# Block loads turned by VectorE, second-layer key heads projected once, and own order tables for the first and last sequences

## The chip, the cores and the metric

The kernel runs on one core of a Trainium2 chip. A core has TensorE (PE in the profile; its weight loads are PEld), VectorE (DVE), ScalarE (ACT), GpSimd (POOL), SyncE (SP), which issues all DMA here, and 16 DMA engines. The metric is the device time of one execution in microseconds. Before the change it is 1343.81 us, the median of 3 runs (1342.85 to 1343.94).

## The reference

Sixteen sequences of 128 tokens, 256 features wide, go through two decoder layers in float32. Each line below is followed by a layer norm of the sum.

```python
x = LN(x + self_attention0(x))            # 16 heads of 16, causal, with biases
x = LN(x + attention(x, ctx, ctx))        # 16 heads of 16, causal, no weights
x = LN(x + moe_attention(x))              # 16 experts' q/k/v/o of width 128, routed per token
x = LN(x + grouped_attention1(x))         # 16 query heads of 16, but 4 key and value heads
x = LN(x + linear_attention(x, ctx))      # relu features of width 64
x = LN(x + swiglu_ffn(x))                 # 704 wide, 8 low-rank experts, 2 per token
```

The fourth one matters here: `q = (x @ Wq).reshape(b, t, 4, 4, 16)`, `k = (x @ Wk).reshape(b, t, 4, 16)`, so four query heads share one key head.

## The kernel before

One sequence is one turn of five stages. A is the first two attentions (`A ..0` and `A ..1`), M the expert attention, C the context side of the fifth, B the fourth and fifth on the sequence's side, F the feed-forward part. The weights stay in on-chip memory. Every engine runs its own list of steps, written out by hand in a string: `ORDER_PE`, `ORDER_ACT`, `ORDER_DVE`, `ORDER_POOL`, `ORDER_SP`. An entry `M6 e.1` means step `e`, part 1, of stage M, for the sequence whose number is the period's less 6; digits after `@` are the PSUM banks that a PE step writes. `periods` runs the whole list once for each period from -2 to 23 and leaves out entries whose sequence does not exist. So five to six sequences are under way in the middle, and in the first and last periods the same order runs with holes. An engine's order is fixed: a step that waits holds everything behind it. Steps wait for each other through semaphores, and a PE step that opens a bank waits until its last content was read (`opened`).

The steps that the text names:

- `A xT0`, `A cT` (PE, lines 427 to 433): two 128x128 transposes each of the loaded x and context, through PSUM; ACT copies them to `A.xT` and to one of three `C.cxT`. `A q`, `A k`, `A v` project; `A.xT` is overwritten by the keys. `A sc0`, `A sc1` are the scores, `A mk` and `A mx` (DVE) mask them and take the maximum, `A ex` (ACT) are sixteen exponentials, `A rr` (DVE) inverts the sums, `A tp` (DVE, line 1071) turns the probabilities in two groups of five block transposes, `A rT`, `A pv`, `A on`, `A pj`, `A y`, `A nm` weight the values, project, add and normalize. `A oT` turns the second attention's result back.
- `M wb`, `M wx`, `M e` (line 568) are the experts' projections, 64 matmuls of 384 columns as 8 parts; `M o` (line 596) the output in 4 parts; `M y` and `M nm` the sum and the norm, with POOL's `M n` between.
- `B xT`, `B q`, `B k` (line 439), `B v`, `B sc` and on are the fourth attention; `B k` projects 256 columns in which each of the 4 key heads stands four times. `B xT4`, `B q4`, `B fq`, `B nd`, `B o4`, `B oT`, `B pj4`, `B y4`, `B nm4` are the fifth.
- `C k`, `C v`, `C fk`, `C kv` (line 626) prepare its context side; `F xT`, `F r`, `F rT`, `F b.0` to `b.5` (line 725), `F l` (735), `F d` (745, 748) and `F z` (752) are the feed-forward part, `F y` and `F nm` its sum and norm.
- SP: `moe_weights` and `context_weights` are issued first, then its table; `A lx` and `A lc` load x and context of the next sequence, and `late_weights` follows the second context.

Of the kernel before, what the change touches and what calls it, by code (L numbers as in the profile page):

```python
# [39 lines left out]

ORDER_PE = """
M6 e.1 | M6 e.2 | M6 e.3 | M6 e.4 | B7 rT@7 | B7 pv@5 | M6 e.5 | B7 pj@5 | M6 e.6 | M6 e.7 | A5 rT@5 | A5 pv0@4
B7 xT4@3 | M6 qkT@6 | A5 pj@1 | B7 q4@7 | M6 s@0 | B7 fq@4367 | C6 k@2 | M6 pT@3 | A5 xT@0 | B7 nd@5 | M6 ao@6
A5 sc1@0347 | C6 v@1 | B7 oT@5 | M6 o.0@0 | B7 pj4@3 | M6 o.1 | M6 o.2 | M6 o.3 | F7 xT@7 | C6 fk@3426 | F7 r@51
F7 b.0@2 | F7 b.1@6 | F7 b.2@7 | B6 xT@0 | C6 kv@4 | B6 q@6 | B6 v@3 | A5 pv1@2 | B6 k@5 | A5 oT@7 | A4 xT0@0
A4 cT@2 | F7 rT@6 | A4 q@0 | F7 b.3@2 | F7 l.0@1 | F7 l.1@3 | F7 l.2@4 | B6 sc@5716 | A4 v@4 | M5 xT@0 | F7 l.3@5
M5 lg@4 | F7 b.4@3 | A4 k@7 | F7 l.4@1 | F7 d.0@04 | F7 d.1 | F7 d.2 | M5 wT@3 | F7 b.5@5 | F7 l.5@2 | M5 wb@7361
F7 d.3 | F7 d.4 | F7 d.5 | A4 sc0@2735 | M5 e.0@0 | F7 z
"""
# [7 lines left out]
ORDER_DVE = """
A5 mk1.1 | A5 mx1.1 | A5 mk1.2 | A5 mx1.2 | M6 rs | A5 mk1.3 | B7 y4 | C6 v | A5 mx1.3 | B7 nm4 | M6 y | A5 tp1.0
M6 nm | F7 lg | A5 tp1.1 | F7 rt | B6 va | A5 rr1 | C6 kb | F7 xm | A5 y1 | F7 l.0 | F7 l.1 | F7 l.2 | A5 nm1
B6 mk.0 | A4 va | B6 mx.0 | B6 mk.1 | B6 mk.2 | M5 rt | F7 l.3 | B6 mk.3 | F7 l.4 | B6 mx.1 | F7 l.5 | B6 mx.2 | F7 z  # L60
B6 mx.3 | A4 mk0.0 | A4 mx0.0 | A4 mk0.1 | A4 mk0.2 | A4 mx0.1 | A4 mk0.3 | A4 mx0.2 | A4 mx0.3 | B6 rr | B6 tp.0
B6 tp.1 | F7 y | A4 rr0 | B6 on | A4 tp0.0 | B6 y3 | A4 tp0.1 | B6 nm3 | F7 nm | A4 on | A4 y0 | M5 mx | A4 nm0
B6 o4 | A4 mk1.0 | A4 mx1.0
"""
# [10 lines left out]
def periods(table):  # L75

    steps = [step.strip().partition("@")[0].split() for step in table.replace("\n", "|").split("|") if step.strip()]
    for t in range(-2, SEQS + 8):
        for stage, step in steps:
            turn = t - int(stage[1:])  # L80
            if 0 <= turn < SEQS:
                name, _, part = step.partition(".")
                yield stage[0], turn, f"{stage[0]} {name}", [int(part)] if part else []
# [1293 lines left out]
```

## Time and profile before

| | |
|---|---|
| median of 3 runs | 1343.81 us |
| profiled execution | 1341.93 us, span 1340.1 us |
| PE busy | 1233.7 us, 92% |
| DVE, ACT, POOL busy | 980.2, 722.9, 457.7 us |
| length of a repeat in the middle | 75.60 us |
| PE idle in the first 168 us / in the last 101 us | 60.8 us / 30.0 us |
| granted PE clock | 0.957 on the mean; half from about 23 to 67 us, in short stretches up to about 160 us, and from about 1280 to 1316 us |

The span is counted from the first instruction to the last. "Busy" of PE holds overlapping of neighbouring matmuls. Where the clock is half, a PE instruction takes about twice the time.

### The profile page before, as it was taken

The page shows a single profiled execution, that of the slowest core. Times are in us where ns is not written, and L with a number is a line of the kernel's source. Part 1 is how long each engine was busy: PE and PEld are TensorE (multiplying, and loading weights), DVE is VectorE, ACT ScalarE, POOL GpSimd, SP SyncE. Part 2 cuts the span into 40 slices and gives each one's busy share as a digit, 9 for nine tenths or more (in the row PEclk, how much of TensorE's full clock was granted, in tenths as well). Part 3 has the DMA queues.
Part 4 walks back from the last instruction along what each step waited for, and adds up shares of the span by engine and source line. Part 5 has one row for each costly group of instructions (what it writes and reads, how often), then busy time and mean ns, then how long its engine had stood idle before and what let it go on. Part 6 is the DMA issues. An engine that isn't in the chain of part 4 may idle for free.

```text
span 1340.1 us, 26218 instructions
## 1 busy us (share of the span) xinstructions
PE 1233.7 (92%) x9562; PEld 962.5 (72%) x9562; DVE 980.2 (73%) x2199; ACT 722.9 (54%) x2607; POOL 457.7 (34%) x581
## 2 busy tenths in 40 slices
...
DMA packets 19151, 23.81 MB, mean 18 GB/s; under 512 B 4816, under 2 KB 16848, under 8 KB 19024
## 3 DMA queue, kind: packets, MB, share of 16 engines
...
## 4 chain that ended last, share of the span: by engine, by line
PE 81%; DVE 6%; issue 2%; ACT 2%; POOL 0%; DVEq 0%; ACTq 0%
PE ps L568 24%; PE ps L596 8%; PE ps L439 7%; PE ps L445 7%; PE ps L735 6%; PE ps L455 4%; PE ps L725 4%; PE ps L465 4%; DVE probsT L1071 4%; PE ps L745 3%; PE ps L433 3%; PE ps L748 3%; PE ps L686 2%; PE ps L626 2%; PE ps L556 1%
## 5 line engine op out<-in xcount | busy, mean ns | idle before, releaser
L568 PE MATMUL ps<-wmoe,m_wx 128*128 128x384 f32 x1024 | 345.3, 491 | 1.2 <-DVE f_rmT L1247 1.1
L568 PEld LDWEIGHTS ps<-wmoe,m_wx 128*128 128x128 f32 x1024 | 193.2, 191 | 129.6 <-issue 7.5
L1071 DVE STREAM_TRANSPOSE probsT<-a_probs 32x512 f32<-32x512 f32 x320 | 224.4, 701 | 7.1 <-ACT a_probs L819 2.4
L988 POOL TENSOR_TENSOR m_wx<-m_wbc,m_xT 128x512 f32<-128x512 f32 x128 | 161.8, 1268 | 188.5 <-PE ps L568 135.9
L819 ACT ACTIVATE a_probs<-a_probs,a_nmax 128x128 f32<-128x128 f32 x512 | 197.5, 391 | 16.5 <-DVE a_nmax L1059 16.3
L1010 POOL TENSOR_TENSOR f_gu<-f_gu 128x384 f32<-128x384 f32 x96 | 94.0, 1000 | 118.8 <-ACT f_gu L909 118.8
L963 POOL TENSOR_TENSOR a_ve<-a_mv,eps 128x1 f32<-128x1 f32 x32 | 6.1, 191 | 324.6 <-DVE a_mv L1045 324.6
L596 PE MATMUL ps<-wmo,m_wbc 128*128 128x256 f32 x512 | 115.7, 379 | 0.5 <-POOL m_wbc L995 0.5
L1071 DVE STREAM_TRANSPOSE probsT<-b_probs 32x512 f32<-32x512 f32 x160 | 112.3, 702 | 2.4
L1053 DVE TENSOR_TENSOR a_probs<-ps,mask 128x512 f32<-128x512 f32 x128 | 86.1, 683 | 27.6 <-PE ps L455 27.0
L596 PEld LDWEIGHTS ps<-wmo,m_wbc 128*128 128x128 f32 x512 | 96.1, 190 | 13.2 <-POOL m_wbc L995 0.7
L995 POOL TENSOR_TENSOR m_wbc<-m_wbc,m_aoT 128x512 f32<-128x512 f32 x64 | 79.4, 1269 | 71.9 <-ACT m_aoT L812 71.9
L819 ACT ACTIVATE b_probs<-b_probs,b_nmax 128x128 f32<-128x128 f32 x256 | 99.1, 389 | 0.8 <-DVE b_nmax L1059 0.5
L725 PE MATMUL ps<-f_xT,wgu 128*128 128x128 f32 (+1 forms) x768 | 98.3, 278 | 0.0
L819 ACT ACTIVATION_READ_ACCUMULATOR a_probs<-a_probs,a_nmax 128x1 f32 x512 | 97.7, 191 | 0.0
L735 PE MATMUL ps<-f_rm,wb 128*128 128x256 f32 (+1 forms) x384 | 93.7, 380 | 3.4 <-DVE f_rm L1233 2.0
L725 PEld LDWEIGHTS ps<-f_xT,wgu 128*128 128x128 f32 (+1 forms) x768 | 89.6, 184 | 3.1 <-issue 3.0
L1059 DVE TENSOR_REDUCE a_nmax<-a_probs 128x4 f32<-128x512 f32 x128 | 85.8, 681 | 2.2
L1241 DVE TENSOR_TENSOR f_gu<-ps,f_gu 128x512 f32<-128x512 f32 x96 | 65.9, 687 | 27.7 <-PE ps L735 21.4
L848 ACT ACTIVATE m_qkv<-ps 128x128 f32<-128x128 f32 x16 | 4.4, 278 | 147.0 <-PE ps L568 147.0
L735 PEld LDWEIGHTS ps<-f_rm,wb 128*128 128x128 f32 (+1 forms) x384 | 65.5, 181 | 12.7 <-DVE f_rm L1233 2.5
L745 PE MATMUL ps<-f_gu,wad 128*128 128x256 f32 x192 | 60.6, 397 | 1.0 <-POOL f_gu L1010 0.9
...
## 6 DMA issues: line engine op xcount, KB each, us to landing
...
a_xin<-in_x SPq DMA_DIRECT2D x16, 128.0 KB, 2.1
a_cx<-in_ctx SPq DMA_DIRECT2D x16, 128.0 KB, 2.0
...
out<-f_res SPq DMA_DIRECT2D x16, 128.0 KB, 1.7
...
```

The source lines that it names most:

```text
L439: mm = nc.tensor.matmul(b[:, m * P:(m + 1) * P], w[:, c, o + m * P:o + (m + 1) * P], src[:, c, :], start=(c == 0), stop=(c == KC - 1))
L445: mm = nc.tensor.matmul(b[:, 0:n], src[:, c, :], w(c), start=(c == 0), stop=(c == KC - 1))
L568: mm = nc.tensor.matmul(b[:, 0:3 * H0], M.wx[:, n % RING, j * P:(j + 1) * P], wmoe[:, c, G * g + j, :], start=(n == 0 and j == 0), stop=(n ...
L596: mm = nc.tensor.matmul(b[:, 0:D], M.wbc[:, g, j * P:(j + 1) * P], wmo[:, G * g + j, :], start=(g == 0 and j == 0), stop=(g == G - 1 and j ...
L725: mm = nc.tensor.matmul(b[0:w, m * P:(m + 1) * P], wgu[:, c, o:o + w], F.xT[:, c, :], start=(c == 0), stop=(c == KC - 1))
L735: mm = nc.tensor.matmul(b[0:w, m * 2 * P:(m + 1) * 2 * P], wb[:, o:o + w], xam[:, m, :, :], start=True, stop=True)
L745: mm = nc.tensor.matmul(ha[:, 0:2 * P], wad[0:w, f, :], g3(f)[:, 1:3, :], start=(f == 0), stop=(f == FC - 1))
L819: a = nc.scalar.activation(p, p, ACT.Exp, bias=S.nmax[:, 4 * j + n:4 * j + n + 1], accum_out=S.rsum[:, h:h + 1])
L988: nc.gpsimd.tensor_tensor(M.wx[:, n % RING, :].rearrange("p (j t) -> p j t", j=G), M.wbc[:, g, :].rearrange("p (j t) -> p j t", j=G), M.xT ...
L1010: nc.gpsimd.tensor_tensor(g3(f), g3(f), u3(f), ALU.mult).then_inc(F.h_sb, 1)
L1053: nc.vector.tensor_tensor(S.probs[:, j, :].rearrange("p (h k) -> p h k", h=4), bank(step, j)[:, :].rearrange("p (h k) -> p h k", h=4), mas ...
L1071: v = nc.vector.transpose(probsT[cols, :, :].rearrange("p g (h q) -> p (g h) q", q=P)[:, :, rows], S.probs[rows, :, :].rearrange("p g (h k ...
```

## The change

1. x and context of a sequence are loaded a second time in a block layout: four DMAs each, `A.xq` and `A.cq`, in pieces of 32 numbers, such that a 32x32 block transpose of the whole tile by DVE gives the turned x and context. The steps `A xt` and `A ct` on DVE take the place of `A xT0` and `A cT` on PE and of two copies on ACT. The plain loads remain.
2. The second layer's keys are projected once per key head (128 columns instead of 256). For this the query and key columns and the output's rows are loaded in another order, in 12 and 4 DMAs.
3. The order tables get a head (up to the seventh period, written out by sequence number), a middle for 12 periods, and a tail. Banks are now looked up per sequence. The middle's order changes too, and the inverse sums of A and M signal by semaphores of their own.

```diff
+FROM, TO = 7, 19
+HEAD_PE = """
+A0 q@2 | A0 k@7 | A0 v@1 | A0 sc0@5317 | A0 rT@7 | A0 pv0@4 | A0 pj@5 | A0 xT@1 | A0 sc1@1056 | A0 pv1@1 | A0 oT@3
+A1 v@6 | A1 q@1 | A1 k@5 | M0 xT@3 | M0 lg@5 | M0 wT@0 | M0 wb@2061 | A1 sc0@7325 | M0 e.0@4 | M0 e.1 | M0 e.2
+M0 e.3 | M0 e.4 | M0 e.5 | M0 e.6 | A1 rT@0 | A1 pv0@1 | M0 e.7 | A1 pj@5 | M0 qkT@2 | M0 s@2 | C0 k@7 | M0 pT@5
+M0 ao@0 | A1 xT@6 | A1 sc1@1024 | M0 o.0@3 | M0 o.1 | M0 o.2 | M0 o.3 | C0 v@5 | C0 fk@4165 | B0 xT@7 | B0 q@7
...
 ORDER_PE = """
...
+M6 pT@7 | A5 xT@2 | B7 nd@4 | M6 ao@3 | A5 sc1@5721 | C6 v@3 | B7 oT@4 | M6 o.0@0 | M6 o.1 | B7 pj4@7 | M6 o.2
+M6 o.3 | F7 xT@5 | C6 fk@2314 | F7 r@50 | C6 kv@2 | B6 xT@4 | F7 b.0@7 | F7 b.1@1 | F7 b.2@3 | B6 q@7 | B6 v@4
+A5 pv1@1 | B6 k@5 | A5 oT@1 | F7 rT@6 | F7 b.3@5 | A4 q@2 | F7 l.0@4 | F7 l.1@6 | F7 l.2@1 | B6 sc@7403 | A4 v@6
+M5 xT@1 | F7 b.4@7 | M5 lg@2 | F7 l.3@6 | A4 k@1 | F7 l.4@2 | F7 d.0@40 | F7 d.1 | F7 d.2 | M5 wT@1 | F7 b.5@6
+F7 l.5@3 | M5 wb@7152 | F7 d.3 | F7 d.4 | F7 d.5 | A4 sc0@7361 | M5 e.0@4 | M5 e.1 | M5 e.2 | M5 e.3 | B6 rT@6
+M5 e.4 | B6 pv@1 | M5 e.5 | A4 rT@7 | B6 pj@2 | M5 e.6 | M5 e.7 | A4 pv0@1 | B6 xT4@3 | M5 qkT@6 | A4 pj@1 | B6 q4@4
+M5 s@7 | F7 z | B6 fq@3421 | C5 k@6
+"""
+TAIL_PE = """
...
+M13 o.2 | M13 o.3 | C13 fk@2650 | F12 xT@4 | F12 b.0@7 | F12 b.1@5 | F12 b.2@1 | F12 r@64 | B13 xT@6 | B13 q@6
...
+B14 pj4@6 | M15 o.2 | M15 o.3 | F14 xT@2 | C15 kv@6 | F14 r@50 | B15 xT@7 | B15 q@5 | B15 v@2 | B15 k@7 | F14 rT@4
+F14 b.0@1 | F14 b.1@4 | F14 l.0@5 | B15 sc@7203 | F14 b.2@4 | F14 l.1@5 | F14 l.2@1 | F14 l.3@4 | F14 l.4@5
...
+TAIL_ACT = """
...
+C15 fr.2 | C15 fr.3 | F14 xc | F14 rx | B15 xc | B15 qs | B15 k | F14 rc | F14 b.0 | F14 b.1 | F14 s.0 | F14 b.2
+B15 ex.0 | B15 ex.1 | B15 ex.2 | B15 ex.3 | F14 s.1 | F14 b.3 | F14 s.2 | B15 rc | F14 b.4 | F14 b.5 | F14 s.3
...
+HEAD_DVE = """
+A0 xt | A0 va | A0 mk0.0 | A0 mx0.0 | A0 mk0.1 | A0 mx0.1 | A0 mk0.2 | A0 mk0.3 | A0 ct | A0 mx0.2 | A0 mx0.3 | A1 xt
+A1 ct | A0 rr0 | A0 tp0.0 | A0 tp0.1 | A0 on | A0 y0 | A0 nm0 | A0 mk1.0 | A0 mx1.0 | A0 mk1.1 | A0 mx1.1 | A0 mk1.2
...
 ORDER_DVE = """
...
+B7 o4 | A5 mk1.0 | A5 mx1.0 | A5 mk1.1 | A5 mx1.1 | A5 mk1.2 | A5 mk1.3 | A5 mx1.2 | A5 mx1.3 | B7 y4 | B7 nm4 | C6 v
+M6 rs | M6 y | A5 tp1.0 | M6 nm | F7 lg | A5 tp1.1 | F7 rt | C6 kb | A5 rr1 | B6 va | F7 xm | A5 y1 | F7 l.0 | F7 l.1
...
+B6 rr | B6 tp.0 | B6 tp.1 | A3 xt | A3 ct | A4 rr0 | B6 on | A4 tp0.0 | B6 y3 | A4 tp0.1 | B6 nm3 | A4 on | A4 y0
+M5 mx | A4 nm0 | F7 y | F7 nm
...
+HEAD_SP = """
+A0 lq | A0 lc | A1 lq | A0 lx | A1 lc | A2 lq | A1 lx | A2 lc | A3 lq | A2 lx | C0 lm | C1 lm | A3 lc | C2 lm
...
 ORDER_SP = """
-F6 st | A2 lx | C4 lm | A1 lc
+A3 lq | A4 lx | A3 lc | F7 st | C4 lm
...
+        def quadrants(t, i):
+
+            return seq(t, i).rearrange("(a j) (c b n) -> b j c a n", a=G, b=G, n=32)
...
+                def a_quadrants():
+                    if A.turn:
+                        sp.wait_ge(A.xT0_sb, nth(A.xT0_sb, 0))
+                        for b in range(G):
+                            load(blocks(A.xq, b), quadrants(x, A.turn)[b, :, :, :, :], A.xq_ld)
+                        sp.wait_ge(A.cT_sb, nth(A.cT_sb, 0))
+                        for b in range(G):
+                            load(blocks(A.cq, b), quadrants(ctx_in, A.turn)[b, :, :, :, :], A.cq_ld)
...
                 moe_weights()
                 context_weights()
-                for stage, turn, step, part in periods(ORDER_SP):
+                for stage, turn, step, part in periods(HEAD_SP, ORDER_SP, TAIL_SP):
...
                 def b_k():
-                    rows_projected(opened("B k", B.k_sb, 1), wqk1, D, B.xT, B.k_ps)
+                    projected_rows(opened("B k", B.k_sb, 1), wqk1, D, 1, B.xT, B.k_ps)
...
+                def a_ctx_turned():
+                    if A.turn >= CTX:
+                        dve.wait_ge(C.fk_ps, G * (A.turn - CTX + 1))
+                    dve.wait_ge(A.cq_ld, nth(A.cq_ld, 16 * G))
+                    nc.vector.transpose(flat(C.cxT[A.turn % CTX]), A.cq[:, :]).then_inc(A.cT_sb, 1)
```

## Rows read from the trace of the kernel before

**Rows 1.** The page: busy time, chain by engine, costliest groups (count, busy us, mean ns)

```profile
PE 1233.7 (92%) x9562; PEld 962.5 (72%) x9562; DVE 980.2 (73%) x2199; ACT 722.9 (54%) x2607; POOL 457.7 (34%) x581
...
PE 81%; DVE 6%; issue 2%; ACT 2%; POOL 0%; DVEq 0%; ACTq 0%
...
L1071 DVE STREAM_TRANSPOSE probsT<-a_probs 32x512 f32<-32x512 f32 x320 | 224.4, 701 | 7.1 <-ACT a_probs L819 2.4
...
L819 ACT ACTIVATE a_probs<-a_probs,a_nmax 128x128 f32<-128x128 f32 x512 | 197.5, 391 | 16.5 <-DVE a_nmax L1059 16.3
```

**Rows 2.** Busy time by stretch: one repeat; length, then busy us of each engine

```profile
528.35:603.95 75.60, 74.70 (x597) 58.65 (x598) 60.79 (x137) 45.16 (x165) 28.39 (x36) 1.00 0.02 7
```

**Rows 3.** Timeline of PE in one repeat: start us, duration us, what [idle before]

```profile
480.93 0.71 PE L677 MATMUL ps<-b_qe,xf 32*128 32x256 f32 x8 [0.38 <-ACT b_qe L887]
...
495.19 0.38 PE L433 MATMUL ps<-cst,f_x 128*128 128x128 f32 x2
...
497.60 2.84 PE L725 MATMUL ps<-f_xT,wgu 128*128 128x128 f32 x24
500.51 0.44 PE L433 MATMUL ps<-cst,b_x 128*128 128x128 f32 x2
500.79 1.87 PE L626 MATMUL ps<-c_vm,b_probs 128*128 128x33 f32 x16
...
505.45 1.16 PE L439 MATMUL ps<-b_xT,wqk 128*128 128x128 f32 x8
...
506.67 0.38 PE L433 MATMUL ps<-cst,a_xin 128*128 128x128 f32 x2
...
509.47 2.76 PE L735 MATMUL ps<-f_rm,wb 128*128 128x256 f32 x12
```

**Rows 4.** Timeline of DVE in the same repeat

```profile
495.40 0.48 DVE L1149 SCALAR_TENSOR_TENSOR m_x<-ps,m_one,m_x 128x256 f32<-128x256 f32 x1 [1.62 <-PE ps L596]
...
496.47 3.54 DVE L1071 STREAM_TRANSPOSE probsT<-a_probs 32x512 f32<-32x512 f32 x5
500.05 0.41 DVE L1049 TENSOR_SCALAR b_x<-m_x,m_mv,m_rstd 128x256 f32<-128x256 f32 x1
```

**Rows 5.** Timeline of SP's DMA issues in the head

```profile
16.21 14.24 SPq L352 DMA_DIRECT2D xqk<-in_x_qk  x1
...
33.87 0.43 SPq L352 DMA_DIRECT2D xf<-in_x_f  x1
```

**Rows 6.** DMA of the first 70 us (packets, MB, share; us to landing), then whole run

```profile
q1 hardware_dynamic: 10384, 16.35, 67.6%
...
xf<-in_x_f SPq DMA_DIRECT2D x1, 128.0 KB, 6.7
```

```profile
a_xin<-in_x SPq DMA_DIRECT2D x16, 128.0 KB, 2.1
```

**Rows 7.** Timeline of DVE in the head, first sequence

```profile
22.97 1.27 DVE L1059 TENSOR_REDUCE a_nmax<-a_probs 128x4 f32<-128x512 f32 x2
27.24 0.25 DVE L1077 RECIPROCAL a_rsum<-a_rsum 128x16 f32<-128x16 f32 x1 [3.01 <-ACT a_probs L819]
```

**Rows 8.** Timeline of PE in the head, first and second sequence

```profile
111.78 7.07 PE L596 MATMUL ps<-wmo,m_wbc 128*128 128x256 f32 x32
...
124.01 0.69 PE L433 MATMUL ps<-cst,b_x 128*128 128x128 f32 x2 [4.50 <-DVE b_x L1049]
...
149.03 14.89 PE L568 MATMUL ps<-wmoe,m_wx 128*128 128x384 f32 x40
```

**Rows 9.** Timeline of PE in the tail, last sequence's experts

```profile
1208.12 2.82 PE L568 MATMUL ps<-wmoe,m_wx 128*128 128x384 f32 x8 [1.11 <-DVE f_rmT L1247]
...
1243.19 5.34 PE L596 MATMUL ps<-wmo,m_wbc 128*128 128x256 f32 x24
```

**Rows 10.** Timeline of DVE in the tail, last sequence's fourth attention

```profile
1263.88 0.69 DVE L1053 TENSOR_TENSOR b_probs<-ps,mask 128x512 f32<-128x512 f32 x1 [0.39 <-PE ps L455]
...
1280.12 7.16 DVE L1071 STREAM_TRANSPOSE probsT<-b_probs 32x512 f32<-32x512 f32 x10
```

More of the change, by code:

```diff
@@ L35 @@
 NCONST = 178
-ORDER_PE = """
[L42 to L46, printed above, removed]
@@ L56 @@
+B0 y3 | B0 nm3 | A2 on | A2 y0 | M1 mx | A2 nm0
 """
 ORDER_DVE = """
[L58 to L61, printed above, removed]
@@ new lines @@
+M14 y | A15 tp1.0 | M14 nm | F13 lg | A15 tp1.1 | F13 rt | B14 va | C14 kb | A15 rr1 | F13 xm | A15 y1 | F13 l.0
+F13 l.1 | F13 l.2 | B14 mk.0 | A15 nm1 | B14 mx.0 | B14 mk.1 | B14 mk.2 | M15 rt | F13 l.3 | B14 mk.3 | F13 l.4
+F13 l.5 | B14 mx.1 | B14 mx.2 | B14 mx.3 | B14 rr | B14 tp.0 | B14 tp.1 | F13 z | B14 on | B14 y3 | B14 nm3 | F13 y
+M15 mx | C15 v | M15 rs | B14 o4 | B14 y4 | B14 nm4 | F13 nm | M15 y | F14 lg | M15 nm | F14 rt | F14 xm | C15 kb
+B15 va | F14 l.0 | B15 mk.0 | B15 mx.0 | B15 mk.1 | F14 l.1 | F14 l.2 | B15 mx.1 | B15 mk.2 | B15 mk.3 | B15 mx.2
@@ new lines @@
+B15 mx.3 | B15 rr | B15 tp.0 | B15 tp.1 | F14 l.3 | F14 l.4 | B15 on | F14 l.5 | B15 y3 | B15 nm3 | F14 z | F14 y
+B15 o4 | B15 y4 | B15 nm4 | F14 nm | F15 lg | F15 rt | F15 xm | F15 l.0 | F15 l.1 | F15 l.2 | F15 l.3 | F15 l.4
+F15 l.5 | F15 z | F15 y | F15 nm
+"""
+HEAD_POOL = """
+A0 vc | A0 xb | A0 n0 | A0 n1 | M0 rn | M0 wx.0 | M0 wx.1 | M0 wx.2 | M0 wx.3 | M0 wx.4 | M0 wx.5 | M0 wx.6 | A1 xb
+M0 wx.7 | A1 n0 | M0 wa.0 | M0 wa.1 | M0 wa.2 | A1 vc | M0 wa.3 | M0 n | C0 vm | A1 n1 | M1 rn | M1 wx.0 | M1 wx.1
@@ L72 @@
 """
[L75 to L83, printed above, removed]
+TAIL_SP = """
+A15 lx | F12 st | C15 lm | F13 st | F14 st | F15 st
+"""
```

193 lines of the change are left out of this document (139 added, 54 removed).

## The prediction

> **What bounds the kernel now.** I read the page first. TensorE (PE) is busy 92% of the span and holds 81% of the chain that ended last [rows 1]. Cut into stretches, the middle of the run repeats every 75.60 us, and PE is busy 74.70 us of each repeat, VectorE (DVE) 60.79 us, ScalarE 45.16 us [rows 2]. So the middle is PE time plus 0.90 us of gaps; the rest lies in the first 200 us and the last 90 us, where one or two sequences are under way and each step waits for the one before it. Sixteen repeats would be 1209.6 us; the other 130.5 us of the 1340.1 us span are fill and drain. The profiled execution took 1341.93 us, 1.9 us under the median of 1343.81: I work against the first and add 1.9 at the end.
>
> **The change, part by part.**
>
> 1. *PE work that goes.* `A xT0` and `A cT` take 0.215 us each (506.45 to 506.67, and on to 507.10) [rows 3]. `B k` drops from eight matmul instructions, 505.45 to 506.45 or 1.00 us, to four: 0.50 us. That is 0.93 us a sequence. Their ScalarE copies go too; ScalarE has room. DVE gains two 128x256 transposes a period. No row shows that form; its ends are a 128x256 elementwise step (0.41 us, `M nm` [rows 4]) and a 32x512 transpose (0.70 us [rows 1]); I take the first, which has its shape. They come where `F y` and its statistics (1.02 us) leave, so the DVE chain there doesn't grow.
>
> 2. *The period's order.* Two things beside the removed work. `F z` moves to just ahead of `B fq`, where PE now stands 0.38 us [rows 3]: minus 0.38. Against that, `C kv` moves ahead of `B xT`, and `F b.0` to `F b.2` go behind it. `B xT` waits for `M nm`, which stands on DVE behind `M y` and the five transposes of `A tp1.0`: `M y` begins at 495.40 when the last `M o` is done, and `M nm` ends at 500.46 [rows 4], 5.3 us after PE went on at 495.19. Today PE fills this with 5.1 us (the three `F b` run 497.60 to about 500.3) and already waits some 0.2 us [rows 3]. After the change it fills it with 2.41 us up to 497.60 and then `C kv`, 1.71 us (500.79 to 502.50), not 2.7. `B xT` would be ready to run at 499.31 and must stand until 500.51: 1.20 us. Behind it stand the whole PE queue, the `F b` first. From 500.51 the rest up to `F l.0` (509.47) loses 0.93 us and 1.71 us and gains 2.7 us, so it starts at about 509.5 as before. Through this stretch nothing is won: the 0.93 us are exchanged for a wait on DVE. What remains is 0.38 us less perhaps 0.1 us at `A oT`, whose cover by the second half of `B k` is gone. I take minus 0.3 us a period, times 12 tabled periods: **minus 3.6 us**. If DVE is not in the way it would be 0.93 + 0.38 = 1.3, minus 15.7 us; that is a rival below.
>
> 3. *The head: a wait on DVE that is new.* `HEAD_DVE` puts `A1 xt` and `A1 ct` ahead of `A0 rr0`. Both wait for the block loads of the second sequence. On SP these stand behind all expert and context weights, and `xqk` alone holds SP from 16.21 to 30.45 us; `xf`, the last, is issued at 33.87 [rows 5]. The eight block loads then leave from 34.35, at 0.43 to 0.71 us each, done at 38 to 40 us. `xf` lands 6.7 us after its issue, at 40.6 [rows 6], and the queue is served in order. Each load has 1024 pieces, 64 per DMA engine; the first 70 us show 10384 packets in 67.6% of 16 engines' time [rows 6], 0.073 us apiece as an upper price for a 128-byte piece: 4.7 us per load. The lower price is nothing. With some 1.2 us each, `A1 cq` is in at about 43.1, and DVE goes on at 43.5. Today DVE has its last maximum at 24.24 and begins `A0 rr0` at 27.24 [rows 7]. Everything of `A0` behind it (transposes, values, both projections, second attention) is one chain, and nothing else has work at that time: **plus 16.3 us**; the ends are 40.3 us (issues of 0.43 us, landing 2.1 us later as in the rest of the run [rows 6], no backlog) and 50.5 us (upper price twice), so plus 13 to plus 23.
> The Trainium skill ("DMA: Bandwidth & Descriptors", the table at its head) says that pieces below 512 bytes miss line rate by a read-modify-write. No row here has 128-byte pieces of this size; by that rule the upper end, 50.5 us, would be nearer, and the sum 7 us higher.
>
> 4. *The rest of the head.* `A1 rT` and `A1 pv0` go ahead of `M0 e.7`; `M0 nm` goes ahead of `A1 tp1.0`. Today `B0 xT` comes at 124.01, after PE stood 4.50 us, where the last `M0 o` ended at 118.8, and the second sequence's experts start at 149.03 [rows 8]. With `M0 nm` first, `B0 xT` starts some 2.2 us after the last `M0 o` instead of 5.2 us, `A1 pv1` follows the transposes at once, and `M1 rt` is no longer behind it. Summed, `M1 e.0` comes 7.5 us earlier relative to `A0`: **minus 7.5 us** (2 to 11; part of this stretch runs at half clock, which may shift).
>
> 5. *The tail.* In its tables the `F b` still stand ahead of `B13 xT` and `B14 xT`, so the 0.93 us holds for some three sequences: minus 2.8. The 1.11 us ahead of `M e` for the bank of `F z` [rows 9] and some 0.5 us more go: minus 1.6. Last comes `B15`. Today `M15 o` ends at 1248.4 and `B15 mk.0` runs 15.5 us later; its exps are cut in two by `F14`, and its transposes start at 1280.12, 31.7 us later [rows 9, 10]. In `TAIL_ACT` the four `B15 ex` are together. Counted from the end of `M15 o`: `M15 nm` +3.4, `B15 xT` +3.5, `q`, `v`, `k` to +6.2, `F14 rT`, `b.0`, `b.1`, `l.0` to +9.4 (about 1 us each), the scores to +10.5, so the mask at +10.5; two DVE steps and a table load, sixteen exps at 0.386 us [rows 1] = 6.2 us, end at +19.7, transposes from +20.2: minus 11.5. The `F14` steps moved into this gap end before `B15 xT4` (h.5 at +32.2, nm3 at +34.6). `F15` has `b.3`, `b.4` ahead of `rT`: plus 0.4. Sum **minus 15.5 us** (9 to 19).
>
> 6. *At nothing.* Late weights in 64-byte pieces: 6144 pieces are 384 per engine, at most 28 us by the price above, done before 80 us; `B0 q` needs them after 130 us. Loads in the period: SP issues `A lq` behind `C lm`, some 20 us into the period; `A xt` comes 40 us later. Without that slack each would cost DVE its landing, about 2 us. SP's eight more issues in the preamble, 3.5 us, end before the barrier at 11.4 us.
>
> Sum: -3.6 + 16.3 - 7.5 - 15.5 = -10.3. 1341.9 - 10.3 + 1.9 = **1333.5 us**.
>
> **Rivals.**
> (a) *DVE is not in the way of `B xT`.* For: the order may start `M y` earlier than today's 495.40 if the last `M o` is earlier. Against: both are tied to the same `M o`. It gives 12 us less: 1321.
> (b) *The head's wait hides or is short.* For: weights may drain faster. Against: SP's 14.24 us at `xqk` and program order. Without it 1317.
> (c) *Slower: the chain `B y4`, `B nm4`, `C v` runs over.* `B pj4` now comes behind `M o.1`, so it ends two `M o` steps before the last one does: 3.5 us, at 5.2 us for three [rows 9]. In that time DVE must do `B y4` with its statistics (1.0 us), wait for POOL (0.9), and do `B nm4` and `C v` (0.8; estimates from steps of 0.41 us like `M nm` [rows 4]), or `M y` slips, and with it `B xT`. I find 0.6 to 0.8 us to spare, which speaks against it; that every one of these is a step that another engine must answer speaks for it. Each 1 us of overrun costs 12 us. It decides from 1.1 us a period beyond the forecast; at 1.5 us it is 1351 us.
> (d) *The small pieces are slow*: DVE resumes at 50.5 us (plus 7), and the tail and head bring 3.5 us less than I sum: 1344, within 0.2%.
>
> **How the numbers follow.** Forecast case 0.50 (1326 to 1341), (a) 0.18, (b) 0.05, (c) 0.12, (d) 0.15. Within 0.2% is 1341.1 to 1346.5, about what a measurement of this kernel can tell from no change. Faster: 0.48 of the forecast case, (a), (b) and half of (d), 0.78. Same: the other half and 0.02 of the forecast case, 0.10. Slower: (c), 0.12. The range must reach (a) and most of (d): 1318 to 1345. The likeliest case alone is 1326 to 1341.
>
> **What would show it.** The middle's repeat: 75.3 us (74.3 under (a), over 76.4 under (c)); PE idle of about 1.2 us ahead of `B xT`, released by DVE `b_x`. DVE idle from about 25 to 43 us, released by a DMA into `a_cq`. Second experts' start near 158 us (149.0 + 16.3 - 7.5). From the last `M o` to the end 80 us instead of 91.7 us. The forecast falls if the repeat is under 74.8 us, or if the DVE wait in the head is under 10 us.

## The result and the profile after

| | before | after |
|---|---|---|
| median, 6 runs each on one chip | 1343.17 us | 1337.88 us |
| lowest to highest | 1341.65 to 1343.94 | 1335.51 to 1338.44 |
| profiled execution / its span | 1341.93 / 1340.1 us | 1335.51 / 1333.7 us |

The ratio of the times is 0.9957, with a 95% interval of 0.9946 to 0.9968: faster by 5.3 us where 10.3 were forecast. The time forecast was 1333.5 us.

The page of the changed kernel, busy time and the chain that ended last (against [rows 1]):

```profile
PE 1219.1 (91%) x9434; PEld 942.9 (71%) x9434; DVE 1001.4 (75%) x2231; ACT 713.0 (53%) x2575; POOL 457.9 (34%) x581
...
PE 86%; DVE 7%; ACT 3%; SPq 2%; issue 2%; POOL 0%; DMA 0%; DVEq 0%; ACTq 0%; POOLq 0%
```

PE lost 14.6 us of busy time, DVE gained 21.2; the span fell by 6.4 us only. To see where, I take the start of `M e.0` of each sequence in both traces as marks. It is the first row of the experts' projections in each sequence (79.47, 149.03 and so on before, 96.08, 160.08 and so on after). The differences between marks give the account, in microseconds:

| stretch | before | after | change | forecast |
|---|---|---|---|---|
| start to `M0 e.0` | 79.47 | 96.08 | +16.6 | +16.3 |
| to `M1 e.0`, to `M2 e.0` | 69.56, 76.92 | 64.00, 76.24 | -6.2 | -7.5 |
| twelve periods to `M14 e.0` | 907.90 | 903.75 | -4.2 | -3.6 |
| to `M15 e.0` | 74.27 | 75.75 | +1.5 | with the next |
| to the end | 131.98 | 117.88 | -14.1 | -15.5 |
| sum | | | -6.4 | -10.3 |

**Head.** DVE's timeline in the changed kernel (start us, duration us, what, [idle before]):

```profile
23.34 1.24 DVE L1180 TENSOR_REDUCE a_nmax<-a_probs 128x4 f32<-128x512 f32 x2
42.82 0.45 DVE L1210 STREAM_TRANSPOSE a_xT<-a_xq 128x256 f32<-128x256 f32 x1 [18.25 <-DMA a_xq<-in_x]
43.63 0.45 DVE L1216 STREAM_TRANSPOSE c_cxT<-a_cq 128x256 f32<-128x256 f32 x1 [0.36 <-DMA a_cq<-in_ctx]
44.00 0.21 DVE L1198 RECIPROCAL a_rsum<-a_rsum 128x16 f32<-128x16 f32 x1
```

SP's DMA issues in the same stretch:

```profile
18.08 13.85 SPq L471 DMA_DIRECT2D xqk<-in_x_qk  x1
...
35.36 0.43 SPq L471 DMA_DIRECT2D xf<-in_x_f  x1
35.83 3.39 SPq L471 DMA_DIRECT2D a_xq<-in_x  x4
39.27 2.81 SPq L471 DMA_DIRECT2D a_cq<-in_ctx  x4
```

DVE stands 18.25 us for the second sequence's block load and goes on with the first sequence's `A0 rr0` at 44.00, against 27.24 [rows 7]. The loads stand in SP's queue behind `xqk` as forecast.

**Middle.** One repeat of the changed kernel (length, then busy us of each engine, as in [rows 2]), and two short stretches elsewhere; the column after the engines' is the granted clock of PE:

```profile
612.13:687.29 75.16, 73.88 (x590) 57.44 (x590) 62.55 (x138) 44.57 (x163) 28.41 (x36) 1.00 0.04 10
...
810.00:815.00 5.00, 4.87 (x29) 4.87 (x30) 4.71 (x14) 1.44 (x5) 0.00 (x0) 0.66 0.21 46
1171.00:1177.00 6.00, 6.00 (x56) 5.28 (x56) 3.92 (x9) 1.52 (x6) 1.95 (x2) 0.72 0.01 3
```

The repeat went from 75.60 to 75.16 us, which over twelve periods is 5.3 us. Two of the twelve took 75.95 us in the kernel before and one takes 75.45 us in the changed one. The two stretches that are in part at half clock lengthen their periods by 1.5 and 1.6 us (76.65 instead of 75.16, and 75.75 instead of the 74.16 to 74.17 that five later runs show without one). They make up 3.1 us of the difference between forecast and trace. The kernel before has no such stretch between 153 and 1278 us. No run shows what sets them off.

PE's timeline in that repeat, and DVE's (against [rows 3, 4]):

```profile
654.39 0.38 PE L569 MATMUL ps<-cst,f_x 128*128 128x128 f32 x2
...
659.79 0.44 PE L569 MATMUL ps<-cst,b_x 128*128 128x128 f32 x2 [1.04 <-DVE b_x L1170]
...
666.13 0.66 PE L843 MATMUL ps<-cst,f_rm 128*128 128x128 f32 x4
...
668.41 2.75 PE L866 MATMUL ps<-f_rm,wb 128*128 128x256 f32 x12
```

```profile
654.66 0.48 DVE L1284 SCALAR_TENSOR_TENSOR m_x<-ps,m_one,m_x 128x256 f32<-128x256 f32 x1 [0.68 <-PE ps L727]
...
659.32 0.41 DVE L1170 TENSOR_SCALAR b_x<-m_x,m_mv,m_rstd 128x256 f32<-128x256 f32 x1
...
660.03 3.58 DVE L1192 STREAM_TRANSPOSE probsT<-a_probs 32x512 f32<-32x512 f32 x5
...
665.79 0.29 DVE L1360 TENSOR_SCALAR f_rm<-f_sm 128x256 f32<-128x256 f32 x1
...
672.36 0.69 DVE L1174 TENSOR_TENSOR b_probs<-ps,mask 128x512 f32<-128x512 f32 x1
```

The wait ahead of `B xT` (659.79) is there, 1.04 us where 1.20 were forecast. More telling is another pair: `f_rm`, done at 666.08, and `F rT`, which reads it, begun at 666.13. PE has no idle time there, yet it could not have come sooner. DVE is busy all the way from `M y` (654.66) to the end of `f_rm`, without a wait that the timeline shows. In the kernel before the pair stood further apart:

```profile
504.44 1.08 PE L465 MATMUL ps<-probsT,a_vc 128*32 128x128 f32 x32 [0.41 <-issue]
...
506.51 0.28 DVE L1225 TENSOR_SCALAR f_rm<-f_sm 128x256 f32<-128x256 f32 x1
...
507.10 0.60 PE L712 MATMUL ps<-cst,f_rm 128*128 128x128 f32 x4
```

There `F rT` began 0.31 us after its input was done, 11.70 us after `M y` (495.40), and PE stood 0.41 us ahead of `A pv1` on the way. The experiments are mostly about this pair.

**Tail.** PE and DVE of the changed kernel, last sequence (against [rows 9, 10]):

```profile
1215.82 13.17 PE L699 MATMUL ps<-wmoe,m_wx 128*128 128x384 f32 x40
...
1252.05 3.62 PE L727 MATMUL ps<-wmo,m_wbc 128*128 128x256 f32 x16
1255.50 0.38 PE L569 MATMUL ps<-cst,f_x 128*128 128x128 f32 x2
```

```profile
1266.19 0.69 DVE L1174 TENSOR_TENSOR b_probs<-ps,mask 128x512 f32<-128x512 f32 x1 [0.39 <-PE ps L594]
...
1275.85 7.16 DVE L1192 STREAM_TRANSPOSE probsT<-b_probs 32x512 f32<-32x512 f32 x10
```

PE goes on from the last `M o` at 1255.50, which I take as its end, as the forecast did. The transposes follow 20.35 us later (forecast 20.2, before 31.7) and the end of the run 78.2 us later (forecast 80, before 91.7).

### The profile page after: what moved, and what is told of

Its sections match the earlier page's. It is cut to its first block, busy times and chain, and to the rows that moved or that the text cites. A ratio compares the mean times of both kernels' runs of the same rounds, so it can differ in the third digit from the quotient of the medians.

```text
span 1333.7 us, 26088 instructions
## 1 busy us (share of the span) xinstructions
PE 1219.1 (91%) x9434; PEld 942.9 (71%) x9434; DVE 1001.4 (75%) x2231; ACT 713.0 (53%) x2575; POOL 457.9 (34%) x581
## 4 chain that ended last, share of the span: by engine, by line
PE 86%; DVE 7%; ACT 3%; SPq 2%; issue 2%; POOL 0%; DMA 0%; DVEq 0%; ACTq 0%; POOLq 0%
PE ps L699 25%; PE ps L727 8%; PE ps L584 7%; PE ps L856 7%; PE ps L578 7%; PE ps L866 6%; PE ps L594 4%; PE ps L604 4%; DVE probsT L1192 4%; PE ps L876 4%; PE ps L569 3%; PE ps L879 3%; PE ps L817 2%; SPq L471 2%; PE ps L687 1%
```

## The experiments

Unless another base is named, each is an edit of the changed kernel. The expectations stand as they were written before the runs.

**1 and 2: the wait in the head, from both of its ends.**

```diff
 HEAD_DVE
-A0 mx0.2 | A0 mx0.3 | A1 xt | A1 ct | A0 rr0
+A0 mx0.2 | A0 mx0.3 | A0 rr0
-A0 mx1.2 | A0 mx1.3 | A0 tp1.0
+A0 mx1.2 | A0 mx1.3 | A1 xt | A1 ct | A0 tp1.0
```

> Edit: in the changed kernel the two DVE steps A1 xt and A1 ct move from ahead of A0 rr0 to just ahead of A0 tp1.0, where DVE stands 2.66 us for exponentials anyway; nothing else changes. Theory (a fixed DVE order makes the first sequence wait for the second one's block loads, and that wait lies wholly on the path): A0 rr0 begins at about 27.3 us instead of 44.00, every later step of the head moves up with it, and the time falls by 16.5 us from 1337.9 to about 1321.4 us (within 2 us). Rival (the later start of the head is partly covered, because the expert weights or the second sequence's own loads would make PE wait anyway): DVE resumes at 27 us too, but the experts' start moves by 10 us or less and the time falls by less than 11 us, to above 1327 us.

```diff
+                stages["A"].turn = 1
+                a_quadrants()
                 moe_weights()
                 context_weights()
```

> Edit: the changed kernel, but SP issues the second sequence's eight block loads ahead of the expert and context weights instead of behind them; DVE's order stays as it is in the changed kernel. SP then waits for A0 ct (22.98 us) before it goes on, so all big weights are issued about 15 us later. Theory (the wait comes from the place of these loads in SP's queue): the loads land near 30 us at the latest, DVE stands only about 3 to 5 us, A0 rr0 begins at 28 to 31 us, and the time falls by 13 to 16 us, to 1322 to 1325 us, unless the later weights are then missing. Rival (the wait is the price of the small pieces themselves, wherever they stand): A1 ct is still not in before 35 us and the time falls by less than 9 us.

Measured: 1322.28 us (ratio to before 0.9846, 0.9830 to 0.9863) and 1321.93 us (0.9835, 0.9815 to 0.9854). DVE of the first:

```profile
27.14 0.25 DVE L1198 RECIPROCAL a_rsum<-a_rsum 128x16 f32<-128x16 f32 x1 [2.66 <-ACT a_probs L948]
```

and of the second:

```profile
27.50 0.45 DVE L1218 STREAM_TRANSPOSE c_cxT<-a_cq 128x256 f32<-128x256 f32 x1 [2.71 <-DMA a_cq<-in_ctx]
```

Both theories held and both rivals fell, though the second run came out a little better than its range: DVE stood 2.71 us instead of 3 to 5. 15.6 and 16.0 us come back. The wait needs two things, DVE's fixed order and the loads' place behind the weights; taking away either is enough. The expert weights were issued from 25.90 us on instead of 11.98, which cost nothing: `M0 e.0` starts at 78.89 and 79.22, against 79.47 in the kernel before.

**3 and 4: the wait ahead of `B xT` in the repeat.**

```diff
 ORDER_PE
-F7 r@50 | C6 kv@2 | B6 xT@4 | F7 b.0@7 | F7 b.1@1 | F7 b.2@3 | B6 q@7 | B6 v@4
+F7 r@50 | F7 b.0@7 | F7 b.1@1 | F7 b.2@3 | B6 xT@4 | C6 kv@2 | B6 q@7 | B6 v@4
```

> Edit: in the changed kernel's middle table the three F b parts go back ahead of B xT, and C kv goes behind B xT, as in the kernel before; DVE's order is untouched. Theory (B xT is held by M nm on DVE, and behind it the next thing late is A tp1.1, whose transposes end at 663.6 us in the repeat that I read, just ahead of A pv1 at 664.12): the wait ahead of B xT falls from 1.04 to about 0.3 us, A pv1 then stands some 0.5 us for the transposes, the repeat goes from 75.17 to about 74.75 us and the time falls by about 5 us, to 1333 us. Rival (the wait is the only thing in the way): the repeat falls to 74.2 us and the time by 12 us, to 1326 us.

```diff
 ORDER_DVE
-M6 rs | M6 y | A5 tp1.0 | M6 nm |
+M6 rs | M6 y | M6 nm | A5 tp1.0 |
```

> Edit: in the changed kernel's middle table on DVE, M nm goes ahead of A tp1.0 instead of behind it; PE's order is untouched. Theory: B xT no longer waits, but DVE stands 0.9 us for POOL ahead of M nm and both groups of five transposes come 1.1 us later, to about 664.7 us in the repeat that I read, so A pv1 waits instead: the repeat gets 0.3 to 0.7 us longer, the time rises by 3 to 8 us, to 1341 to 1346 us. Rival (the wait ahead of B xT is the only thing in the way): the repeat falls to 74.2 us and the time by 12 us, to 1326 us.

Measured: 1334.43 us (0.9945, 0.9925 to 0.9965) and 1351.38 us (1.0066, 1.0049 to 1.0083). PE of the first in its repeat:

```profile
653.85 0.38 PE L569 MATMUL ps<-cst,f_x 128*128 128x128 f32 x2
...
659.24 0.44 PE L569 MATMUL ps<-cst,b_x 128*128 128x128 f32 x2
...
663.17 1.08 PE L604 MATMUL ps<-probsT,a_vc 128*32 128x128 f32 x32 [0.42 <-issue]
...
665.59 0.66 PE L843 MATMUL ps<-cst,f_rm 128*128 128x128 f32 x4 [0.34 <-DVE f_rm L1360]
```

The wait ahead of `B xT` shrank below what the timeline shows, and PE stood 0.42 us at `A pv1` and 0.34 us at `F rT` instead, which began 11.74 us after `F xT`, exactly as without the edit. The repeat stayed at 75.16 us. Neither theory nor rival held. The 3.4 us of the median are not the edit's doing as far as the trace can tell: of the 3.7 us between the spans, 3.1 are the two half-clock stretches, which this run did not have, and 0.6 arose before `M0 e.0`.

The second rose by 13.5 us, where 3 to 8 were expected. PE and then DVE in its repeat:

```profile
665.43 0.42 PE L569 MATMUL ps<-cst,b_x 128*128 128x128 f32 x2
...
671.67 1.82 PE L604 MATMUL ps<-probsT,a_vc 128*32 128x128 f32 x32 [1.14 <-issue]
```

```profile
663.68 0.41 DVE L1170 TENSOR_SCALAR b_x<-m_x,m_mv,m_rstd 128x256 f32<-128x256 f32 x1 [1.01 <-POOL m_rstd L1085]
```

`B xT` runs without a wait and the repeat is 76.26 us: DVE stands 1.01 us for POOL, everything behind it on DVE slips, and 1.10 us arrive in the repeat. A wait on PE was taken away twice and nothing was won.

**5: more cover for PE on both sides of `F rT`.** Beside edit 3:

```diff
 ORDER_PE
-B6 v@4 | A5 pv1@1 | B6 k@5 | A5 oT@1 | F7 rT@6 | F7 b.3@5 | A4 q@2 | F7 l.0@4 | F7 l.1@6
+B6 v@4 | F7 b.3@5 | A5 pv1@1 | B6 k@6 | A5 oT@1 | F7 rT@3 | A4 q@2 | A4 v@6 | F7 l.0@4 | F7 l.1@2
```

> The run before this one showed the repeat unchanged (75.16 us) though the wait ahead of B xT was gone, so the first theory is replaced. New theory: the repeat is closed by a chain that leaves PE: last M o, M y, A tp1.0, M nm, A tp1.1 and the router's steps on DVE, F rT on PE, its copy on ACT, its product on DVE, F l.0 on PE. In the changed kernel F xT begins at 654.39, F rT at 666.13 and F l.0 at 668.41, of which PE fills all but 1.04 us. Edit: F b.0 to b.2 ahead of B xT (C kv behind) and also F b.3 ahead of A pv1, so PE has 0.9 us more to do ahead of F rT; and A v moved to ahead of F l.0, so F l.0's wait stays covered; three banks renamed for it. New theory: as the chain keeps its length and what is left behind it on PE is 0.9 us less, the repeat falls from 75.16 to 74.2 to 74.4 us, and the time to 1325 to 1328 us (from 1337.9, with 12 periods). Rival (another limit, such as A tp1.1 ahead of A pv1, holds the repeat): 75.1 to 75.2 us, time 1334 to 1338 us.

Measured: 1358.07 us (1.0114, 1.0097 to 1.0131), repeat 77.17 us. The edit brought a wait of its own:

```profile
683.04 1.97 PE L866 MATMUL ps<-f_rm,wb 128*128 128x256 f32 x8 [1.25 <-ACT a_qo L957]
```

`F l.1` had been given the bank that `A q` had just filled, and ACT copies that late. The run says nothing for or against the theory, apart from one number: `F xT` to `F rT` was 11.75 us again, now without any idle time of PE that the timeline shows.

**6: the kernel before, with half of `B k` left out.** It leaves out the second half of the key columns; all heads read the first.

> Edit: the kernel before, with B k leaving out the second 128 of its 256 key columns (four matmul instructions instead of eight; the scores of all heads read the first 128, so the output is another one): this saves the 0.50 us of PE per sequence that the change also saves, and nothing else is touched. Theory (the PE work that the change removes lies between the last M o and F rT, where a DVE chain sets the pace): in the repeat that I read F rT starts at 507.10 and its input is ready at 506.79, so only 0.25 us can be won: the repeat goes from 75.60 to 75.3 to 75.4 us and the time falls by 3 to 5 us, to 1338 to 1340 us. Rival (PE is busy 92% and so every microsecond taken off it counts): repeat 75.10 us, time 8 us less, 1335 us.

Measured: 1338.80 us (0.9969, 0.9959 to 0.9980); the repeat, as in [rows 2]:

```profile
526.38:601.67 75.29, 74.38 (x593) 58.20 (x594) 60.31 (x137) 44.63 (x165) 28.40 (x36) 1.00 0.02 7
```

0.50 us of PE work went, 0.30 us arrived in the repeat, and `M y` to `F rT` shrank from 11.70 us to 11.47, the figure of the changed kernel. That is what the new theory forecast (0.25 us to be won, repeat 75.3 to 75.4).

**7: the two DVE transposes moved into that stretch.** No work added, PE's order untouched:

```diff
 ORDER_DVE
-A5 tp1.0 | M6 nm | F7 lg
+A5 tp1.0 | M6 nm | A4 xt | A4 ct | F7 lg
-B6 tp.1 | A3 xt | A3 ct | A4 rr0
+B6 tp.1 | A4 rr0
```

> Edit: the changed kernel, with the two DVE transposes of x and context (0.43 us each) moved within the repeat: from ahead of A rr0 to behind M nm, that is into the stretch from M y to F rT; head and tail follow suit. No work is added anywhere, and PE's order is untouched; PE has 1.04 us of idle time ahead of B xT just before. Theory (DVE's chain from M y to F rT closes the repeat): M y to F rT grows from 11.47 to about 12.3 us, the repeat from 75.16 to 75.8 to 76.0 us, and the time by 8 to 10 us, to 1346 to 1348 us. Rival (PE's work closes it and DVE has room, being busy 75% of the span): the repeat stays at 75.16 us and the time at 1338 us.

Measured: 1345.27 us (1.0018, 1.0008 to 1.0028), 7.4 us more, of which twelve longer repeats are 5.6. PE:

```profile
673.27 0.66 PE L843 MATMUL ps<-cst,f_rm 128*128 128x128 f32 x4 [0.34 <-DVE f_rm L1360]
```

`M y` (661.15) to `F rT` grew from 11.47 to 12.12 us, the repeat from 75.16 to 75.63. The rival (no change, since DVE is busy 75% of the span) fell; the theory's sign and mechanism held, its size did not quite: of 0.86 us moved, 0.65 reached `F rT` and 0.47 the repeat. The missing 0.18 us are a second pair of the same kind, `A tp0.1` on DVE and `A pv0` on PE. First the changed kernel, then this one:

```profile
708.56 2.14 DVE L1192 STREAM_TRANSPOSE probsT<-a_probs 32x512 f32<-32x512 f32 x3
...
710.80 1.08 PE L604 MATMUL ps<-probsT,a_va 128*32 128x128 f32 x32
```

```profile
715.43 2.15 DVE L1192 STREAM_TRANSPOSE probsT<-a_probs 32x512 f32<-32x512 f32 x3
...
717.76 1.08 PE L604 MATMUL ps<-probsT,a_va 128*32 128x128 f32 x32
```

In the changed kernel `A pv0` begins 0.10 us after its transposes end (710.70); with the two DVE steps gone from ahead of them, the transposes end 0.18 us before it and PE no longer waits. Counted from `M y`, `A pv0` comes at 56.14 us and here at 56.61: 0.47 us later.

**8 and 9: can the stretch be shortened?** Experiment 8 is an edit of experiment 1's kernel, and 9 one of experiment 8's. The first repeats experiment 5 with banks that do not collide (`F l.1` takes that of `F rT`, and six later steps change places between banks 2 and 3):

> Edit: the changed kernel with A1 xt and A1 ct behind A0's maxima (the run that gave 1322.3 us), and in the middle table the move of F b.3 and A v from the run before, with other banks: there PE waited 1.25 us at F l.1 for ACT's copy of A q out of the bank that I had given it, and 0.86 us at M xT, so that run did not test the theory. F l.1 now gets the bank of F rT; B sc, M lg, F l.4, F l.5, M wb and A sc0 swap two banks. Theory (the repeat is closed by the DVE chain from the last M o to F rT, 11.75 us in every run so far, and by PE's work behind F rT): PE has 0.9 us less behind F rT, of which up to 0.4 us come back as a wait of M xT for A nm1 on DVE: the repeat is 74.2 to 74.7 us and the time 1310 to 1317 us. Rival (some other wait holds the repeat): 75.1 us or more, time 1322 us or above.

Measured: 1317.99 us (0.9812, 0.9799 to 0.9825), the fastest kernel of this study, 4.3 us under experiment 1; but the repeat is 75.03 us, 0.13 less instead of 0.5 to 1. PE:

```profile
650.92 0.66 PE L843 MATMUL ps<-cst,f_rm 128*128 128x128 f32 x4
...
657.95 1.16 PE L856 MATMUL ps<-f_xT,wgu 128*128 128x128 f32 x8 [0.33 <-DVE b_probs L1174]
```

`F rT` starts 11.46 us after `M y` once more, and what PE saved behind it ran into the next answer of DVE, `B mk.0`, 17.74 us after `M y` (17.70 in the changed kernel). The profiled executions of experiments 1 and 8 lie 2.5 us apart (spans 1318.7 and 1316.2). Of this, 1.5 us are in the twelve periods and 1.6 behind `M15 e.0` (119.5 and 117.9 us to the end), and the head gives 0.5 back. The other 1.8 us of the 4.3 come from comparing medians, as experiment 1's profiled execution was the fastest of its four.

The second puts the router's steps ahead of the second group of transposes. On ACT, `A oc` also goes behind `F rc`:

```diff
 ORDER_DVE
-F7 lg | A5 tp1.1 | F7 rt | C6 kb
+F7 lg | F7 rt | A5 tp1.1 | C6 kb
 ORDER_PE
-A5 pv1@1 | B6 k@6 | A5 oT@1 | F7 rT@3 | A4 q@2 | A4 v@6
+B6 k@6 | F7 rT@3 | A4 v@6 | A5 pv1@1 | A4 q@2 | A5 oT@1
```

> The last run gave 1318.0 us and a repeat of 75.03 us, not 74.2 to 74.7: PE had 0.9 us less behind F rT, but 7.0 us after F rT it stood again, 0.33 us, at F b.4, whose bank waits for B mk.0 on DVE. B mk.0 began 6.28 us after F rT there and 6.23 us after it in the changed kernel, and M y to F rT took 11.46 and 11.47 us. So DVE sets the pace from M y to B mk.0, 17.7 us of each repeat, in which it stands some 1.0 us (0.66 of it for ACT's copy of F rT). Edit, on top of the last run: on DVE F rt goes ahead of A tp1.1, and on PE F rT and B k go ahead of A pv1, with A v between; ACT's A oc goes behind F rc. The transposes then cover the 0.66 us. Theory: DVE's stretch gets 0.6 us shorter and the repeat falls to 74.3 to 74.6 us, the time by 5 to 8 us to 1310 to 1313 us. Rival (DVE's pace does not matter; PE is short of work only by chance at F b.4): the repeat stays at 75.0 us.

Measured: 1330.08 us (0.9906, 0.9890 to 0.9923), 12.1 us more than experiment 8, repeat 75.96 us. PE, then DVE:

```profile
652.92 0.60 PE L843 MATMUL ps<-cst,f_rm 128*128 128x128 f32 x4
```

```profile
657.49 0.42 DVE L1241 TENSOR_TENSOR a_qe<-ps,a_rsum 128x256 f32<-128x256 f32 x1 [1.10 <-PE ps L569]
```

The wait of 0.66 us for ACT's copy of `F rT` was gone, and one of 1.10 us for PE's `A oT` was there instead, since `A pv1` now came behind the later transposes. `F rT` came 9.86 us after `M y` (643.06), 1.60 sooner, and yet `M y` to `B mk.0` is 18.29 us, 0.55 more, and the repeat 0.93 more. The sign of my forecast was wrong. So the distance from `M y` to `F rT` does not set the repeat by itself; what DVE still has to do up to `B mk.0` counts as well, and of what the pace there is made I had a wrong picture. The other 0.38 us of the repeat arise on PE at the next step, `M lg`.

**10: `M0 nm` in the head.** Only `M0 nm | A1 tp1.0` back to `A1 tp1.0 | M0 nm` in `HEAD_DVE`.

> Edit: in the changed kernel's head table on DVE, M0 nm goes back behind A1 tp1.0, as in the kernel before; nothing else. Theory (my step 4: some 3 of the 7.5 us that the rest of the head gives come from M0 nm standing first): B0 xT starts about 2.7 us later than 135.59 us, the second sequence's experts 2 to 3 us later than 160.08 us, and the time rises by about 2.5 us to 1340 us. Rival (the transposes of A1 tp1.0 are what is late next, so their order does not matter): the experts' start moves by under 0.7 us and the time stays within 1 us of 1337.9 us.

Measured: 1342.25 us (0.9994, 0.9984 to 1.0004), 4.4 us more. PE:

```profile
139.02 0.69 PE L569 MATMUL ps<-cst,b_x 128*128 128x128 f32 x2 [3.08 <-DVE b_x L1170]
...
165.04 14.58 PE L699 MATMUL ps<-wmoe,m_wx 128*128 128x384 f32 x40
```

In the changed kernel the same two rows are:

```profile
135.59 0.44 PE L569 MATMUL ps<-cst,b_x 128*128 128x128 f32 x2 [0.22 <-DVE b_x L1170]
...
160.08 14.47 PE L699 MATMUL ps<-wmoe,m_wx 128*128 128x384 f32 x40
```

The time rose by 4.4 us where the theory had 2.5; its rival (no change) fell. `M0 e.0` to `M1 e.0` is 69.60 us, in the kernel before 69.56, in the changed one 64.00 (65.2 to 65.5 in eight of the other runs). Not all of the 5.6 us is this step's. From where PE leaves the last `M0 o` to `B0 xT` it is 2.9 us more than in the changed kernel, the same as the longer wait (3.08 instead of 0.22). Another 1.2 us arise ahead of the last `M0 o`, which the edit does not touch, and 1.5 us behind `B0 xT`. In both PE was granted less clock: a mean of 0.93 instead of 0.98 from `M0 e.0` to `B0 xT`, and 0.63 instead of 0.71 from there to `M1 e.0`. So the step is worth 2.9 us by itself. Whether the longer wait also brought on some of the half clock behind it, no run separates.

**11: the last sequence's exponentials cut in two again.**

```diff
 TAIL_ACT
-B15 ex.0 | B15 ex.1 | B15 ex.2 | B15 ex.3 | F14 s.1 | F14 b.3 | F14 s.2 | B15 rc | F14 b.4 | F14 b.5 | F14 s.3 | F14 s.4 | F14 s.5
+F14 s.1 | F14 s.2 | B15 ex.0 | F14 b.3 | F14 b.4 | F14 s.3 | F14 b.5 | F14 s.4 | F14 s.5 | B15 ex.1 | B15 ex.2 | B15 ex.3 | B15 rc
 TAIL_DVE
-B15 mx.3 | B15 rr | B15 tp.0 | B15 tp.1 | F14 l.3 | F14 l.4 | B15 on | F14 l.5
+B15 mx.3 | F14 l.3 | F14 l.4 | F14 l.5 | B15 rr | B15 tp.0 | B15 tp.1 | B15 on
```

> Edit: in the changed kernel's tail tables the last sequence's exponentials are cut in two again: on ACT, F14 s.1, s.2 go ahead of B15 ex.0 and F14 b.3 to b.5, s.3 to s.5 between B15 ex.0 and ex.1, and on DVE F14 l.3 to l.5 ahead of B15 rr, as the middle's order has them. Theory (my step 5: 11.5 us of the tail's gain come from the exponentials being together): the transposes of B15 start 8 to 11 us later than the 20.35 us after the end of the last M o that the changed kernel shows, and the time rises by 7 to 11 us, to 1345 to 1349 us. Rival (F14's steps have to be done before the end anyway, so what B15 loses F14 gives back): the time rises by less than 3 us.

Measured: 1351.13 us (1.0064, 1.0048 to 1.0081), 13.3 us more. DVE's timeline, and the window from the last `M o` on (length, busy us of PE, PEld, DVE, ACT, POOL, then the granted clock) of this kernel:

```profile
1287.65 7.15 DVE L1192 STREAM_TRANSPOSE probsT<-b_probs 32x512 f32<-32x512 f32 x10
```

```profile
1255.00:1350.00 95.00, 63.89 (x381) 51.05 (x379) 38.09 (x97) 30.23 (x82) 16.12 (x23) 0.79 0.02 5
```

The window of the changed kernel:

```profile
1255.00:1334.00 79.00, 59.84 (x380) 47.98 (x378) 37.55 (x96) 30.00 (x82) 16.17 (x23) 0.87 0.02 6
```

The transposes start 31.8 us after the last `M o` (ended about 1255.8), 11.5 us later than in the changed kernel: the very term of the forecast. The end is 3.7 us later still from `M15 e.0` on (133.1 us instead of 117.9, of which 11.5 are the transposes). With PE idle longer, its mean clock in this window is 0.79 instead of 0.87, and its busy time 4.05 us more for the same work.

**12: long pieces.** The block loads read whole rows, so x and context are turned wrongly.

> Edit: the changed kernel, but the block loads read 32 whole rows each, in pieces of 1024 bytes instead of 128 bytes; bytes and DMA count are the same. The columns are thus left in the wrong order, so x and context are turned wrongly and the output is another one: only the time counts. Theory (pieces of 128 bytes cost SP some time to issue, 0.6 to 0.85 us a load instead of about 0.4, and nothing visible in landing): in the head the eight issues end some 2.5 us sooner and A0 rr0 begins at 41 to 42 us instead of 44.00; the repeat stays at 75.16 us; the time falls by 2 to 3 us, to about 1335.5 us. The Trainium skill (DMA: Bandwidth & Descriptors, the table at its head) has pieces under 512 bytes missing line rate; if that weighed here, landing in the repeat would fall from 2.2 us to well under 2 us, and the head would win 4 us or more.

Measured: 1337.43 us (0.9960, 0.9945 to 0.9975), no difference from the changed kernel that the runs can tell. DVE's timeline and SP's issues:

```profile
41.93 0.45 DVE L1216 STREAM_TRANSPOSE c_cxT<-a_cq 128x256 f32<-128x256 f32 x1 [0.26 <-DMA a_cq<-in_ctx]
```

```profile
33.69 2.00 SPq L471 DMA_DIRECT2D a_xq<-in_x  x4
35.73 1.81 SPq L471 DMA_DIRECT2D a_cq<-in_ctx  x4
```

The eight issues took 3.85 us instead of 6.25 and ended at 37.5 instead of 42.1, but DVE could turn the last data only 4.4 us after that instead of 1.5. DVE went on at 42.30, 1.7 us sooner, a little short of the 2 to 3 that I gave to SP. The load of `xf` just ahead in the queue, issued at 33.21, took 7.1 us to land, so the earlier issues ran into data still under way. In the repeat the loads of x land 1.9 us after their issue instead of 2.2, those of context 1.7 instead of 2.1, and the repeat is 75.16 us with either.

By the rule that I had weighed (the Trainium skill, "DMA: Bandwidth & Descriptors", the table at its head) pieces under 512 bytes miss line rate. What the trace shows of it here is 0.3 to 0.4 us in landing, and nothing in the repeat.

## Why the prediction was right in part and wrong in part

**Step 1, PE's work and DVE's price.** The transposes take 0.43 to 0.45 us where 0.41 was taken from a row of another kind. Right.

**Step 2, the period.** Forecast 75.3, measured 75.16; the wait ahead of `B xT` 1.20 and 1.04. What failed is the reason. I wrote that through this stretch nothing is won, since the 0.93 us "are exchanged for a wait on DVE" at `B xT`, and that without that wait the period would be 74.3 (rival (a)). Experiments 3 and 4 took that wait away by two ways and the repeat was 75.16 and 76.26 us. The PE work that the change removes lies between `M y` and `F rT`, and there DVE's chain of 11.4 us is the limit: 11.46 to 11.47 us from `M y` to `F rT` in the changed kernel, with the three `F b` ahead, with the two covers, and in the kernel before with half of `B k`. In the kernel before it was 11.70, and 0.23 us was all that there was to win in it. The other 0.21 of the 0.44 us came behind `F rT`, where I had put the 0.38 us of `F z`. So the forecast of the period came near partly by luck: it placed the limit at `B xT`, and the real one, a little further on, gave nearly the same number. What the error cost shows in rival (a), which gave 1.0 us a period for the removal of a wait that turned out to be worth nothing. A right reading was possible. In the trace before, PE already stood 0.41 us ahead of `A pv1`, and `F rT` began 0.31 us after its input was ready; those rows belonged to the argument. The "some 0.2 us" of waiting that I read ahead of `B xT` is not there: that row [rows 3] has no idle time.

**Step 3, the head's wait.** Forecast +16.3, measured +16.8 at `A0 rr0` and +16.6 at `M0 e.0`; experiments 1 and 2 show cause and size. The upper end of 50.5 us did not come; DVE went on at 44.00. SP's preamble, taken at nothing, did end later than the forecast's barrier: its last issue was at 11.59, so the main part began at 11.98 instead of 11.63, 0.35 us.

**Step 4, the rest of the head.** Forecast -7.5, measured -6.2 with -5.6 of it before `M1 e.0`. The part of `M0 nm` was right: PE reaches `B0 xT` 2.7 us after it leaves the last `M0 o` instead of 5.2, and experiment 10 confirms it with 2.9 us. The whole term was 1.3 us too large. Of the rest, 2.5 us came ahead of the last `M0 o` and 0.5 behind `B0 xT`; how much of this is the order of steps and how much the clock (0.98 instead of 0.92 up to `B0 xT`) stays open.

**Step 5, the tail.** Right in its main term: 11.5 us of 15.5, with the transposes at +20.35 for +20.2, confirmed by experiment 11. Wrong in "the 0.93 us holds for some three sequences: minus 2.8" and in "minus 1.6" for the waits ahead of `M e`: in the five runs without a half-clock stretch there, `M14 e.0` to `M15 e.0` is 74.16 to 74.17 us, against 74.27 before. For the first, step 2 gives the likely reason, removed PE work that DVE's chain covers; experiment 6, which also has 0.50 us less of it, shows 74.28 us here. Some 2 us came back in the tail: from the transposes to the end it is 57.9 us instead of 60.0, and 78.2 us from the last `M o` instead of the 80 forecast. The mean granted clock was higher there (0.87 instead of 0.78 from the last `M o` on), but the order of `F14`'s steps differs too, and no run separates the two.

**The rivals.** (a) fell with the result, a repeat of 75.16 us and not 74.3, and experiments 3 and 4 show that its gain was not there to be had; (b) fell with the 18.25 us that DVE stood and experiments 1 and 2; (c) by the repeat, as the chain `B y4`, `B nm4`, `C v` was done 0.68 us before `M y`. (d)'s slow pieces fell with DVE going on at 44.00 instead of 50.5 and with experiment 12, though its other half, less from head and tail than summed, is what happened.

**The sum.** Of the 3.9 us between forecast and trace, 3.1 are the two half-clock stretches, which no step of mine held. Without them the rest of the head and the tail are 1.3 us short each, the head's wait is 0.3 us over, and the middle is 2.0 us better than forecast. These four leave only about 0.9 us between them, so the sum is closer than its terms. Open: what sets off the half-clock stretches, what of the head's gain is clock, and whether an order exists that shortens DVE's 17.7 us; two tries did not find it.
